# A two-layer graph transformer on one core: sums of squares on TensorE, an int8 product without GpSimd, later loads for the weight rounding, re-laid counts, and expert pieces rounded on ScalarE

## The chip, the core and the metric

The kernel runs on 1 core of one Trainium2 chip. The metric is the device time of one execution in microseconds (us). Five engines take part: PE (TensorE), DVE (VectorE), ACT (ScalarE), POOL (GpSimd) and SP (SyncE), which here only issues DMAs.

## The reference, cut to what matters

```python
xn = _layernorm(x)                                   # x: 1250 nodes x 1024
x = x + gnn0(xn, sparse W) + linear_attention(xn)    # layer 0
x = x + _L0_ffn_ref(_layernorm(x))                   # int8 product
xn = _layernorm(x)
x = x + gcn(xn, edges) + feature_attention(xn)       # layer 1, 16 heads, 256 random features
x = x + experts(_layernorm(x))                       # 8 experts, top 2

def _L0_ffn_ref(lhs, rhs):
    lhs_scale = max|lhs| over a row / 127;  rhs_scale = max|rhs| over a column / 127
    q = clip(round(lhs / lhs_scale)) @ clip(round(rhs / rhs_scale))
    return q * lhs_scale * rhs_scale
def _kernel_features(x, random_matrix):
    return (elu(x @ random_matrix) + 1) / 16
```

`gnn0` multiplies by a 1024x1024 matrix that is summed up from edge weights; `gcn` uses a matrix of counts of the 20000 edges.

## The kernel before, in words

Activations lie transposed in SBUF, `x_t` (tile `xres`): 8 tiles of 128 features by 1254 node columns, in three chunks of 418. A matrix product in float32 is done as three products of rounded halves (`mm3`: high x high at L76, low x high at L77, high x low at L78), so every weight item (128x1024) and every activation is first split into a high half (a cast) and a low half (a subtraction). The program is a row of stages; in each, engines run their own instruction streams and meet at semaphores.

- **lkv, lout** (0 to 518 us): layernorm, keys, values and output of the linear attention. Not touched.
- **out0** (522.6 to 733.6): `product` adds attention times `Wo` to x, one item per output tile; the eviction is L1316 on VectorE. Beside it run two things. `Quantiser` rounds the int8 weights: per item SyncE loads `ffn_rhs` into one of three slots (L1382), VectorE takes column maxima (L1404), TensorE turns and spreads them (L1390, L1396), VectorE scales and rounds, SyncE stores to `rhs_s` (L1386). GpSimd (`last_weights`) adds the last edge weights into `w_flat` (L211) and ten counts into `cnt_flat` (L219), then signals `w_all_added`. SyncE, at the end of its stream, waits for that signal, loads two items of `w_flat` (L1143), and GpSimd adds the other parts to them by accumulating DMAs (L1210).
- **sparse** (733.6 to 872.6): the product with the summed matrix. For each pair of items GpSimd first does its share of counts, then the accumulating DMAs (L1182).
- **ffn8** (872.6 to 1002): `int8_product`. Statistics: VectorE centres a row (L384), ScalarE squares it (L392), VectorE adds pairs (L378), TensorE takes the sum per node by matmuls with one column (`node_sums`, L338). Then VectorE normalises and rounds 24 pieces (L1579 to L1581), TensorE multiplies, ScalarE scales by column, GpSimd scales by node (L1616) and sums columns of the new x for the next mean (L1610), VectorE adds to x (L1586).
- **ln2 and vh** (1004 to 1297.5): the second layernorm (`layernorm`, with `Squares` again and the mean matmuls of `spread_mean`, L403), then values.
- **fa** (1300.8 to 1839): `feature_attention`, eight passes of two heads. A pass has 10 steps j over tokens (TensorE L1975, ScalarE relu and exp L2004/L2006, VectorE L2078, TensorE L1940 sums k features times v), then ScalarE copies that sum (`kv_rows`, L2024), TensorE turns it (`turn_sums`, L1949), and 12 steps x over the q features follow (L1994, L2004/L2006, L2098, L1957). In between, TensorE works off the projections of this and the next pass in steps of three matmuls (`gemm_step`, L76 to L78): 12 of 16 among the j steps, two ahead of `turn_sums`, two behind it. In the same stage 72 pieces of expert weights, 9 a pass, pass through: SyncE loads a piece into one of two slots of `raw` (L1853), POOL casts (L1892) and subtracts (L1894), SyncE stores both halves (L1858, L1859). Two weight items of the stage itself go through the same slots, before the first and the fifth piece of a pass (turns 0 and 5 of 11). A slot is loaded anew when `split` says that its low half is done; POOL may only write the item of turn 5 when the pass's six projection chunks are done (`chunk_done`, 6p+6). After each piece POOL adds one or two counts.
- gcn, out1, route, experts follow, to 2636 us.

`COUNT_SHARES` says how many of the 160 counts each place takes. The order of each engine is the order in which the program is written.

Of the kernel before, what the change touches and what calls it, by code (L numbers as in the profile page):

```python
# [11 lines left out]
P = 128  # L12
N = 1250
D = 1024
KT = D // P
# [65 lines left out]
def gps_kernel(nc, a, out):  # L81
# [27 lines left out]
    with ctx, main:  # L109
# [31 lines left out]
        rhs_s = dram("rhs_s", [KT, P, ITEM])  # L141
# [222 lines left out]
        class Squares:  # L364


            def __init__(self, name):
                self.centred, self.squared = sem(name + "_centred"), sem(name + "_squared")
                self.paired, self.used = sem(name + "_paired"), sem(name + "_squares_summed")
# [4 lines left out]
            def vector(self, dve, mean):  # L374

                def pair(g):
                    dve.wait_ge(self.squared, 2 * g + 2)
                    dve.tensor_tensor(self.row(2 * g), self.row(2 * g), self.row(2 * g + 1), ALU.add).then_inc(self.paired, 1)  # L378

                for g in range(KT // 2):  # L380
                    if g >= 2:
                        dve.wait_ge(self.used, g - 1)
                    for k in (2 * g, 2 * g + 1):
                        dve.tensor_tensor(rows(self.row(k)), rows(x_t[:, k, :]), mean, ALU.subtract).then_inc(self.centred, 1)  # L384
                    if g:
                        pair(g - 1)
                pair(KT // 2 - 1)

            def scalar(self, act):
                for k in range(KT):  # L390
                    act.wait_ge(self.centred, k + 1)
                    act.activation(self.row(k), self.row(k), ACT.Square).then_inc(self.squared, 1)  # L392

            def tensor(self, pe):
                for g in range(KT // 2):
                    pe.wait_ge(self.paired, g + 1)
                    node_sums(pe, 7, self.row(2 * g), first=(g == 0), only=(g == KT // 2 - 1)).then_inc(self.used, 1)
# [9 lines left out]
        def inverse_std(dve, link, squares, rstd, var, std, t, var_in, rooted):  # L407

            dve.wait_ge(squares.used, KT // 2)
# [5 lines left out]
        def layernorm(name, unsummed=()):  # L415
# [46 lines left out]
            def tensor(pe):  # L462
                spread_mean(pe, [sum_row] + [x_t[:, k, :] for k in unsummed]).then_inc(wide, 1)
# [651 lines left out]
        def product(name, items, bias, k_tiles=KT, per=ITEM, parts=1, load=None, prep=None,  # L1115
# [250 lines left out]
        class Quantiser:  # L1366


            def __init__(self):
                name = "rhs"  # L1370
                kept = spare["kept"][:, :, :].rearrange("p a b -> p (a b)")
                self.raw = [kept[:, ITEM * n:ITEM * n + ITEM] for n in range(3)]
                self.whole = kept[:, 3 * ITEM:4 * ITEM]
                self.top, self.diag, self.least = (kept[:, 4 * ITEM + P * n:4 * ITEM + P * n + P] for n in range(3))
                self.raw_in = [sem(f"{name}_raw{n}") for n in range(3)]
# [3 lines left out]
            def load(self, sp, m):  # L1379
                if m >= 3:  # L1380
                    sp.wait_ge(self.done, m - 2)
                sp.dma_start(self.raw[m % 3], a["ffn_rhs"][m]).then_inc(self.raw_in[m % 3], 16)  # L1382
# [18 lines left out]
            def column_tops(self, dve, m):  # L1401
                by_column = self.raw[m % 3].rearrange("p (k f) -> p f k", k=KT)
                dve.wait_ge(self.raw_in[m % 3], 16 * (m // 3 + 1))
# [14 lines left out]
            def round(self, dve, m):  # L1418
                item = self.raw[m % 3]
# [7 lines left out]

# [87 lines left out]
        def int8_product(beside):  # L1515
# [10 lines left out]
            weights_in = sem(name + "_weights_in")  # L1526
# [5 lines left out]
            by_node, added, summed = sem(name + "_scaled_by_node"), sem(name + "_rows_added"), sem(name + "_summed")  # L1532
# [1169 lines left out]
```

## Time and profile before

| | |
|---|---|
| three runs | 2631.27, 2623.73, 2627.73 us (median 2627.73) |
| the profiled execution | 2637.68 us, its span 2635.9 us |
| PE busy | 2193.5 us, 83% of the span |
| DVE busy | 1128.2 us, 43% |
| POOL busy | 1219.9 us, 46% |
| ACT busy | 572.6 us, 22% |
| mean granted TensorE clock | 0.899 of 2.4 GHz |

The span is the time from the first to the last recorded instruction; the device time of the same execution is 1.8 us longer. Busy shares are means over stages with different limits, so the parts below are read stage by stage.

### The profile page before, as it was taken

What the parts mean: (1) busy time and instruction counts of PE and PEld (TensorE: products, weight loads), DVE (VectorE), ACT (ScalarE), POOL (GpSimd) and SP (SyncE); (2) the same over time, 40 slices, a digit from 0 to 9 for tenths busy, and PEclk for the clock granted to TensorE, in tenths of its full rate; (3) what the DMA queues carried; (4) which work ended last, traced back from release to release, by engine and by line L of the source; (5) the groups of instructions that cost most, each with busy time, mean ns of one, the idle gap of its engine ahead of it and who ended that gap; (6) DMA issues with size and microseconds to landing.
All of it is one profiled execution on the core that took longest, in us unless ns stands there. A gap on an engine that the chain in (4) does not pass through costs nothing. (4 is left out here: it accounts for less than half of the span.)

```text
span 2635.9 us, 32081 instructions
## 1 busy us (share of the span) xinstructions
PE 2193.5 (83%) x12447; PEld 1937.4 (74%) x12447; DVE 1128.2 (43%) x1551; ACT 572.6 (22%) x920; POOL 1219.9 (46%) x715
## 2 busy tenths in 40 slices
PE   4999879777387565899999999996798983799997
PEld 4988868577387554899966666662798983789896
DVE  7676847654334594422145555554403104111111
ACT  4212223310010212100043333332101021112221
POOL 2187868433333364544378888887223100111111
PEclk9999989888688676899999999997899965899999
DMA  6654556597654201432166667776612149487963
GB/s 234 240 113 102 106 150 158 65 175 108 144 117 77 64 1 40 139 76 57 27 217 225 221 222 224 239 235 210 248 43 97 57 142 384 128 282 253 317 205 55
DMA packets 253528, 408.35 MB, mean 155 GB/s; under 512 B 145864, under 2 KB 170207, under 8 KB 247011
## 3 DMA queue, kind: packets, MB, share of 16 engines
q1 hardware_dynamic: 80556, 280.01, 30.7%
q0 software_dynamic: 148512, 58.56, 15.0%
q10 hardware_dynamic: 24342, 68.19, 8.4%
q8 instruction: 77, 1.26, 0.2%
q14 instruction: 41, 0.33, 0.0%
HBM read 252.26 MB, written 153.74 MB: 154 GB/s over the span
## 5 line engine op out<-in xcount | busy, mean ns | idle before, releaser
L76 PE MATMUL ps<-rh,wh 128*128 128x418 f32 x1344 | 505.4, 376 | 116.5 <-DVE rl L1470 75.5
L219 POOL DMA_INDIRECT cnt_flat<-edge_counts x160 | 325.6, 2035 | 373.8 <-DMA cnt_flat<-edge_counts 323.4
L77 PE MATMUL ps<-rl,wh 128*128 128x418 f32 x1344 | 482.4, 359 | 0.0
L78 PE MATMUL ps<-rh,wl 128*128 128x418 f32 x1344 | 481.4, 358 | 0.0
L76 PE MATMUL ps<-wh,rh 128*128 128x256 f32 x1280 | 370.0, 289 | 45.8 <-DVE xres L802 23.7
L211 POOL DMA_INDIRECT w_flat<-edge_weights x160 | 336.2, 2101 | 143.7 <-issue 59.0
L76 PEld LDWEIGHTS ps<-rh,wh 128*128 128x128 f32 x1344 | 260.1, 194 | 172.4 <-issue 122.5
L77 PE MATMUL ps<-wl,rh 128*128 128x256 f32 x1280 | 367.2, 287 | 0.0
L78 PE MATMUL ps<-wh,rl 128*128 128x256 f32 x1280 | 367.1, 287 | 0.0
L76 PEld LDWEIGHTS ps<-wh,rh 128*128 128x128 f32 x1280 | 248.8, 194 | 49.0 <-DVE xres L802 25.3
L77 PEld LDWEIGHTS ps<-rl,wh 128*128 128x128 f32 x1344 | 261.1, 194 | 7.3 <-issue 3.6
L78 PEld LDWEIGHTS ps<-rh,wl 128*128 128x128 f32 x1344 | 259.9, 193 | 3.6
L77 PEld LDWEIGHTS ps<-wl,rh 128*128 128x128 f32 x1280 | 248.7, 194 | 0.0
L78 PEld LDWEIGHTS ps<-wh,rl 128*128 128x128 f32 x1280 | 248.3, 194 | 0.0
L1894 POOL TENSOR_TENSOR wl<-raw,wh 128x1024 fp32r<-128x1024 f32 (+2 forms) x88 | 195.8, 2225 | 7.5
L2438 POOL DMA_INDIRECT slot_x<-xn_tok,route_ints x27 | 26.3, 975 | 338.6 <-POOLq L102 166.8
L2004 ACT ACTIVATE fa_scratch<-ps 128x418 f32<-128x418 f32 (+2 forms) x176 | 96.9, 551 | 336.4 <-PE ps L1994 175.0
L76 PE MATMUL ps<-expert_high,slot_x_high 128*128 x432 | 142.8, 331 | 14.3 <-SPq L2431 10.1
L1892 POOL CAST wh<-raw 128x1024 fp32r<-128x1024 f32 (+2 forms) x88 | 141.6, 1609 | 27.8 <-PE ps L78 25.4
L77 PE MATMUL ps<-expert_low,slot_x_high 128*128 x432 | 139.9, 324 | 0.0
L78 PE MATMUL ps<-expert_high,slot_x_low 128*128 x432 | 139.9, 324 | 0.0
L2098 DVE SCALAR_TENSOR_TENSOR fa_scratch<-ps,fa_scratch 128x418 f32<-128x418 f32 x96 | 57.0, 594 | 120.9 <-ACT fa_scratch L2006 119.9
(341 smaller groups left out, 3451.3 us busy)
## 6 DMA issues: line engine op xcount, KB each, us to landing
raw<-moe SPq DMA_DIRECT2D x64, 512.0 KB, 5.2
moe_hi<-wh SPq DMA_DIRECT2D x64, 512.0 KB, 2.6
moe_lo<-wl SPq DMA_DIRECT2D x64, 512.0 KB, 4.1
expert_high<-moe_hi SPq DMA_DIRECT2D x16, 1376.0 KB, 14.6
expert_low<-moe_lo SPq DMA_DIRECT2D x16, 1376.0 KB, 18.6
w_flat<-small_rows POOLq DMA_DIRECT2D x4, 4096.0 KB, 26.7
raw<-w_flat POOLq DMA_DIRECT2D x24, 512.0 KB, 5.7
expert_high<-moe_hi SPq DMA_DIRECT2D x8, 1536.0 KB, 25.0
```

The lines of the kernel that those rows point to most:

```text
L76: pe.matmul(out, lh, rh, start=first, stop=False)
L77: pe.matmul(out, lh, rl, start=False, stop=False)
L78: return pe.matmul(out, ll, rh, start=False, stop=last)
L211: pool.indirect_dma_start(out=w_flat[c][:, :], out_offset=bass.IndirectOffsetOnAxis(ap=self.w_index[:, t:t + 1], axis=0), in_=self.weight[ ...
L219: pool.indirect_dma_start(out=cnt_flat[:, :], out_offset=bass.IndirectOffsetOnAxis(ap=self.c_index[:, t:t + 1], axis=0), in_=self.count[:, ...
L1892: pool.tensor_copy(high, raw[:, at % 2, 0:size]).then_inc(rounded, 1)
L1894: pool.tensor_tensor(low, raw[:, at % 2, 0:size], high.bitcast(F32), ALU.subtract).then_inc(split, 1)
L2004: act.activation(dst, src, ACT.Relu, scale=-1.0).then_inc(relued, 1)
L2098: dve.scalar_tensor_tensor(qf[:, x % 4, :], ps[:, q_bank(x), 0:CH], 0.0, ex[:, x % 3, 0:CH], ALU.max, ALU.add).then_inc(qfeat, 1)
L2438: pool.indirect_dma_start(out=slot_x[:, t % 2, :], out_offset=None, in_=xn_tok[:, :], in_offset=bass.IndirectOffsetOnAxis(ap=to.slot_token ...
```

## The change

Five edits. (1) `rhs_s` is kept in bfloat16 (whole numbers), the `Quantiser` has four slots, its first load waits until all attention rows are ready, and later loads go one item earlier. (2) `Squares` sums on TensorE: 128x128 ones times each squared row (three chunks), one copy of the sum row on ScalarE, ten matmuls that turn it; no pair sums on VectorE. It is used in ffn8 and in ln2. (3) In ffn8 GpSimd only does counts: the scaling by node goes to VectorE, the sums for the next mean to TensorE (`add_to_mean`), the weights are cast from bfloat16 by ScalarE; 5 PSUM banks in place of 8; ln2 loses its mean matmuls. (4) The counts are re-laid. (5) Among the random features ScalarE rounds the high half of all 72 pieces, after the steps j = 1, 3, 5, 7, 9 and x = 1, 4, 7, 10; GpSimd only subtracts.

```diff
             def vector(self, dve, mean):
...
+                for k in range(KT):
+                    if k >= 4:
+                        dve.wait_ge(self.used, k - 3)
+                    dve.tensor_tensor(rows(self.row(k)), rows(x_t[:, k, :]), mean, ALU.subtract).then_inc(self.centred, 1)
             def scalar(self, act):
...
+                act.wait_ge(self.used, KT)
+                act.copy(rows(tmp[0:1, 0, :]), setB[0:1, :, :]).then_inc(self.row_in, 1)
             def tensor(self, pe):
-                for g in range(KT // 2):
-                    pe.wait_ge(self.paired, g + 1)
-                    node_sums(pe, 7, self.row(2 * g), first=(g == 0), only=(g == KT // 2 - 1)).then_inc(self.used, 1)
+                for k in range(KT):
+                    pe.wait_ge(self.squared, k + 1)
+                    for c in range(3):
+                        last = pe.matmul(setB[:, c, :], ones, self.row(k)[:, CH * c:CH * c + CH], start=(k == 0), stop=(k == KT - 1))
+                    last.then_inc(self.used, 1)
+                pe.wait_ge(self.row_in, 1)
+                for j in range(TT):
+                    w = min(P, NT - P * j)
+                    last = pe.matmul(ps[0:w, 7, j:j + 1], tmp[0:1, 0, P * j:P * j + w], ones[0:1, 0:1],
+                                     start=(j == 0), stop=True, skip_group_check=True)
+                last.then_inc(self.turned, 1)
...
-                spread_mean(pe, [sum_row] + [x_t[:, k, :] for k in unsummed]).then_inc(wide, 1)
+                pe.sem_inc(wide, 1)
...
-                        for m in range(3):
-                            quantiser.load(sp, m)
+                        sp.wait_ge(ready, k_tiles)
+                        quantiser.load(sp, 0)
+                        quantiser.load(sp, 1)
                         load(4)
+                        quantiser.load(sp, 2)
                         load(5)
+                        quantiser.load(sp, 3)
...
-                                if n + 2 < KT:
-                                    quantiser.load(sp, n + 2)
+                                if n + 3 < KT:
+                                    quantiser.load(sp, n + 3)
...
                     def add(n):
-                        dve.wait_ge(by_node, n + 1)
+                        dve.wait_ge(scale_kept, 3)
+                        dve.wait_ge(scaled, n + 1)
+                        link(dve.tensor_tensor(moved(n), moved(n), scale_row[:, cols], ALU.mult))
                         dve.tensor_tensor(x_t[:, m, cols], x_t[:, m, cols], moved(n), ALU.add).then_inc(added, 1)
...
                     beside(pool, 0)
-                    for n in range(ALL):
-                        pool.wait_ge(scaled, n + 1)
-                        pool.tensor_tensor(moved(n), moved(n), scale_row[:, columns(n // KT)], ALU.mult).then_inc(by_node, 1)
-                        if n >= 2:
-                            sum_up(n - 2)
...
                     squares.scalar(act)
+                    cast_weights(0, 4)
                     act.wait_ge(var_in, 1)
                     act.activation(std, var, ACT.Sqrt).then_inc(rooted, 1)
+                    cast_weights(4, KT)
...
+                        if n >= 4:
+                            add_to_mean(n - 4)
...
                             size, at = MOE_PIECES[n][2], turn_of(n)
+                            pool.wait_ge(piece_rounded, n + 1)
+                            pool.tensor_tensor(m_low[n % 2][:, 0:size], raw[:, at % 2, 0:size],
+                                               m_high[n % 2][:, 0:size].bitcast(F32), ALU.subtract).then_inc(split, 1)
                             beside(pool, n)
...
+                    def round_piece(n):
+                        size, at = MOE_PIECES[n][2], turn_of(n)
+                        act.wait_ge(raw_in[at % 2], 16 * (at // 2 + 1))
+                        if n >= 2:
+                            act.wait_ge(m_out[n % 2], 32 * (n // 2))
+                        act.copy(m_high[n % 2][:, 0:size], raw[:, at % 2, 0:size]).then_inc(piece_rounded, 1)
...
                             relu_exp(k_ex(w, j), k_bank(w, j), p * ACTS + j + 1)
...
+                            if j in ROUND_AFTER_K:
+                                round_piece(PARTS * p + ROUND_AFTER_K.index(j))
                         act.wait_ge(kv_used, p * TT + TT)
                         act.copy(kv_rows, ps[0:VW, 0, 0:2 * M]).then_inc(kv_moved, 1)
...
-        COUNT_SHARES = {"out0": [2] * 5, "sparse": [0, 0, 0, 4, 0, 4, 0, 4], "ffn8": [12], "vh": [50],
-                        "fa": ([1] * 8 + [2]) * 4 + [1] * 36}
+        COUNT_SHARES = {"out0": [2] * 5, "sparse": [0, 0, 0, 3, 0, 3, 0, 2], "ffn8": [24], "vh": [46], "fa": [1] * 72}
```

What the change does to two queues, row by row. First the DMA stream of SyncE at the head of out0 (`l_o` are the items of Wo, `ffn_rhs` the int8 weights), before:

```order
L1143 DMA raw<-l_o 128x1024 x2
L1382 DMA kept_rows<-ffn_rhs 128x1024 x3
L1143 DMA raw<-l_o 128x1024 x4
L1386 DMA rhs_s<-kept_rows 128x1024
L1382 DMA kept_rows<-ffn_rhs 128x1024
L1386 DMA rhs_s<-kept_rows 128x1024
L1382 DMA kept_rows<-ffn_rhs 128x1024
```

and with the change:

```order
L1144 DMA raw<-l_o 128x1024 x2
L1387 DMA kept_rows<-ffn_rhs 128x1024 x2
L1144 DMA raw<-l_o 128x1024
L1387 DMA kept_rows<-ffn_rhs 128x1024
L1144 DMA raw<-l_o 128x1024
L1387 DMA kept_rows<-ffn_rhs 128x1024
L1144 DMA raw<-l_o 128x1024 x2
L1391 DMA rhs_s<-kept_rows 128x1024
L1387 DMA kept_rows<-ffn_rhs 128x1024
```

The loads of `ffn_rhs` now lie between loads of `l_o`, and the fourth is issued ahead of the first store.

Then ScalarE among the random features, from the step j = 6 of the first pass to its step x = 1; the copy of 65x512 is `kv_rows`. Before:

```order
L2004 ACTIVATE fa_scratch<-ps 128x512
L2006 ACTIVATE fa_scratch<-fa_scratch 128x512
L2004 ACTIVATE fa_scratch<-ps 128x512
L2006 ACTIVATE fa_scratch<-fa_scratch 128x512
L2004 ACTIVATE fa_scratch<-ps 128x512
L2006 ACTIVATE fa_scratch<-fa_scratch 128x512
L2004 ACTIVATE fa_scratch<-ps 98x512
L2006 ACTIVATE fa_scratch<-fa_scratch 98x512
L2024 COPY fa_scratch<-ps 65x512
L2004 ACTIVATE fa_scratch<-ps 128x418
L2006 ACTIVATE fa_scratch<-fa_scratch 128x418
L2004 ACTIVATE fa_scratch<-ps 128x418
```

and with the change, from the cast behind j = 7 to that behind x = 1:

```order
L2028 CAST wh<-raw 128x1024
L2015 ACTIVATE fa_scratch<-ps 128x512
L2017 ACTIVATE fa_scratch<-fa_scratch 128x512
L2015 ACTIVATE fa_scratch<-ps 98x512
L2017 ACTIVATE fa_scratch<-fa_scratch 98x512
L2028 CAST wh<-raw 128x1024
L2044 COPY fa_scratch<-ps 65x512
L2015 ACTIVATE fa_scratch<-ps 128x418
L2017 ACTIVATE fa_scratch<-fa_scratch 128x418
L2015 ACTIVATE fa_scratch<-ps 128x418
L2017 ACTIVATE fa_scratch<-fa_scratch 128x418
L2028 CAST wh<-raw 128x1024
```

A cast of a piece (128x1024, from `raw`) now stands behind every second step, one of them directly ahead of the copy of `kv_rows`.

## Rows read from the trace of the kernel before

**Rows 1.** Busy time by stretch (TensorE clock and DMA share at the end): one pass of the random features.
```profile
1574.00:1637.70 63.70, 60.88 (x277) 40.43 (x278) 33.39 (x48) 25.07 (x45) 52.90 (x31) 1.00 0.68 217
```

**Rows 2.** Waits of VectorE in the output stage: total us, times, longest us.
```profile
DVE kept_rows L1404 <- DMA kept_rows<-ffn_rhs: 53.8, 5, 16.2
```

**Rows 3.** Timeline (start us, length us, operation), end of the output stage: GpSimd and SyncE's queue.
```profile
684.88 1.97 POOL L219 DMA_INDIRECT cnt_flat<-edge_counts  x1 [12.37 <-DMA cnt_flat<-edge_counts]
...
696.75 1.13 SPq L1143 DMA_DIRECT2D raw<-w_flat  x2
...
703.18 1.87 POOL L1210 DMA_DIRECT2D raw<-w_flat  x2 [16.32 <-DMA raw<-w_flat]
712.18 0.86 POOL L1210 DMA_DIRECT2D raw<-w_flat  x1 [7.13 <-DMA raw<-w_flat]
...
717.83 0.86 POOL L1210 DMA_DIRECT2D raw<-w_flat  x1 [2.33 <-DMA raw<-w_flat]
```

**Rows 4.** Timeline of the sparse stage: a count on GpSimd, a late matmul on TensorE.
```profile
774.18 1.97 POOL L219 DMA_INDIRECT cnt_flat<-edge_counts  x1 [1.92 <-DMA cnt_flat<-edge_counts]
...
836.63 0.69 PE L76 MATMUL ps<-rh,wh 128*128 128x418 f32 x1 [7.01 <-issue]
```

**Rows 5.** Timeline, statistics of the int8 stage: VectorE, TensorE, VectorE.
```profile
879.06 4.21 DVE L384 TENSOR_TENSOR tmp<-xres,kept_rows 128x1254 f32<-128x1254 f32 x3 [6.67 <-ACT kept_rows L1624]
...
903.39 8.53 PE L338 MATMUL ps<-cst,tmp 128*128 128x1 f32 x40 [4.31 <-DVE tmp L378]
...
911.96 0.23 DVE L410 TENSOR_SCALAR col<-ps 128x9 f32<-128x9 f32 x2 [2.97 <-PE ps L338]
```

**Rows 6.** Groups of VectorE, product of the int8 stage, 918.9 to 932.1 us.
```profile
L1580 DVE TENSOR_TENSOR tmp<-tmp,kept_rows 128x418 f32<-128x418 f32 x8 | 4.8, 595 | 0.3
...
L1581 DVE TENSOR_SCALAR rh<-tmp 128x418 fp32r<-128x418 f32 x8 | 3.4, 427 | 0.3
```

**Rows 7.** The same groups from 932.1 to 981.6 us.
```profile
L1580 DVE TENSOR_TENSOR tmp<-tmp,kept_rows 128x418 f32<-128x418 f32 x16 | 18.7, 1170 | 0.6
L1581 DVE TENSOR_SCALAR rh<-tmp 128x418 fp32r<-128x418 f32 x17 | 14.5, 854 | 0.6
```

**Rows 8.** Timeline of TensorE, start of the second layernorm.
```profile
1004.06 4.52 PE L403 MATMUL ps<-tmp,cst 128*128 128x418 f32 x6 [9.75 <-PEq L102]
1008.37 2.66 PE L403 MATMUL ps<-xres,cst 128*128 128x418 f32 x6
```

**Rows 9.** Timeline of ScalarE: the cast of one 128x1024 item to high halves, output stage.
```profile
590.43 1.05 ACT L1245 CAST wh<-raw 128x1024 fp32r<-128x1024 f32 x1 [12.93 <-PE ps L78]
```

**Rows 10.** Timeline, random features, last pass: GpSimd and SyncE's queue around one piece.
```profile
1798.11 2.34 POOL L1894 TENSOR_TENSOR wl<-raw,wh 128x1024 fp32r<-128x1024 f32 x1
...
1801.31 4.14 SPq L1853 DMA_DIRECT2D raw<-moe  x2
...
1806.83 1.04 POOL L1892 CAST wh<-raw 128x1024 fp32r<-128x1024 f32 x1 [1.74 <-DMA raw<-moe]
```

**Rows 11.** Timeline of ScalarE in the pass of rows 1.
```profile
1585.22 0.63 ACT L2006 ACTIVATE fa_scratch<-fa_scratch 128x512 f32<-128x512 f32 x1
...
1593.67 0.63 ACT L2006 ACTIVATE fa_scratch<-fa_scratch 128x512 f32<-128x512 f32 x1
...
1600.17 0.58 ACT L2024 COPY fa_scratch<-ps 65x512 f32<-65x512 f32 x1 [1.96 <-PE ps L1940]
...
1609.60 0.52 ACT L2004 ACTIVATE fa_scratch<-ps 128x418 f32<-128x418 f32 x1 [3.82 <-PE ps L1994]
```

**Rows 12.** Timeline of TensorE in the same pass.
```profile
1602.33 0.35 PE L78 MATMUL ps<-rh,wl 128*128 128x418 f32 x1
...
1612.99 1.57 PE L1957 MATMUL ps<-fa_scratch 128*128 128x418 f32 x4
```

**Rows 13.** Timeline of TensorE in the output stage, after a wait.
```profile
606.71 0.77 PE L1396 MATMUL ps<-kept_rows,cst 128*128 128x128 f32 x2 [2.39 <-DVE kept_rows L1426]
...
609.87 0.35 PE L77 MATMUL ps<-rl,wh 128*128 128x418 f32 x1
```

More of the change, by code:

```diff
@@ L413, in inverse_std, with layernorm @@
             newton(dve, link, rstd, var, t)
[L415 removed]
+        def layernorm(name):
             var, rstd, std, t = (col[:, n, :] for n in range(1, 5))
@@ L1371, in __init__ @@
                 kept = spare["kept"][:, :, :].rearrange("p a b -> p (a b)")
[L1372 to L1375, printed above, removed]
+                self.raw = [kept[:, ITEM * n:ITEM * n + ITEM] for n in range(4)]
+                self.whole = kept[:, 4 * ITEM:4 * ITEM + ITEM // 2].bitcast(BF16)
+                at = 4 * ITEM + ITEM // 2
+                self.top, self.diag, self.least = (kept[:, at + P * n:at + P * n + P] for n in range(3))
+                self.raw_in = [sem(f"{name}_raw{n}") for n in range(4)]
                 self.topped, self.turned, self.inverted = sem(name + "_tops"), sem(name + "_turned"), sem(name + "_inverse")
@@ L1379, in load @@
             def load(self, sp, m):
-                if m >= 3:
-                    sp.wait_ge(self.done, m - 2)
-                sp.dma_start(self.raw[m % 3], a["ffn_rhs"][m]).then_inc(self.raw_in[m % 3], 16)
+                if m >= 4:
+                    sp.wait_ge(self.done, m - 3)
+                sp.dma_start(self.raw[m % 4], a["ffn_rhs"][m]).then_inc(self.raw_in[m % 4], 16)
             def store(self, sp, m):
@@ L1418, in round @@
             def round(self, dve, m):
-                item = self.raw[m % 3]
+                item = self.raw[m % 4]
                 wk = item.rearrange("p (k f) -> p k f", k=KT)
@@ L1624, in _, with cast_weights @@
                     act.copy(rows(mean_row), setA).then_inc(mean_kept, 1)
+                    def cast_weights(lo, hi):
+                        for m in range(lo, hi):
+                            act.wait_ge(whole_in[m % 4], 16 * (m // 4 + 1))
+                            act.copy(weights[m], whole[m % 4]).then_inc(weights_cast, 1)
                     squares.scalar(act)
+                    cast_weights(0, 4)
                     act.wait_ge(var_in, 1)
                     act.activation(std, var, ACT.Sqrt).then_inc(rooted, 1)
+                    cast_weights(4, KT)
                     for c in range(3):
@@ L1652, in _, with add_to_mean @@
                     broadcast_chunks(pe, 0, dcolq, scale_in)
-                    pe.wait_ge(weights_in, 16 * KT)
+                    pe.wait_ge(weights_cast, KT)
+                    def add_to_mean(n):
+                        c, m = n // KT, n % KT
+                        if n == 0:
+                            pe.wait_ge(scale_kept, 3)
+                        pe.wait_ge(added, n + 1)
+                        pe.matmul(setA[:, c, :], mean_of, x_t[:, m, columns(c)], start=(m == 0), stop=(m == KT - 1))
                     for n in range(ALL):
@@ L1667, in _ @@
                         last.then_inc(done, 1)
+                        if n >= 4:
+                            add_to_mean(n - 4)
+                    for n in range(ALL - 4, ALL):
+                        add_to_mean(n)
         def node_major(beside, *before):
@@ L1887, in _, with halve @@
                     carried["next"] = 2
-                    def halve(at, high, low):
+                    def halve(at, high, low, item):
                         size = high.shape[-1]
```

68 lines of the change are left out of this document (24 added, 44 removed).

## The prediction

> **What bounds the kernel now.** I read the shares of busy time first: TensorE is busy for 83% of the span, no other engine for half, but every stage has its own limit. So I went by stretches, then by the waits and timelines of each stage that the diff touches. Among the random features one pass of 63.70 us holds 60.88 us of TensorE work at a granted clock of 1.00 [rows 1]: TensorE is the bound, and any wait put into its path costs its full length. GpSimd is busy for 52.90 us of the same pass, beside TensorE and never ahead of it. In the output stage VectorE waits five times, 53.8 us in all, for loads of the int8 weights [rows 2]. Behind it GpSimd issues the last count at 684.88, only then SyncE loads at 696.75 and GpSimd accumulates from 703.18 on [rows 3]. In the sparse stage a count takes 1.97 us and 1.92 us of waiting before it, and TensorE stands still for 7.0 us where an item came late [rows 4]. In the statistics of the int8 stage the sums come out of 40 thin matmul records in 8.53 us, after VectorE's pair sums [rows 5].
>
> What a measurement can tell from no change is about 0.3%, 7.9 us.
>
> **The parts, one by one.**
>
> *Output stage.* Each wait of VectorE goes over to TensorE, since turning and widening stand in its stream. With a fourth slot and loads kept off the attention rows nearly all five go. But the stage ends with GpSimd's and SyncE's chain [rows 3]: the count at 684.88 is done by about 687, and the loads go out at 696.75, so 10 us lie between what `w_all_added` allows and what SyncE does, since its stores of rounded items stand ahead. That is the gain as far as the quantiser gets earlier. The first accumulating round takes 9.0 us (703.18 to 712.18), a later one 5.65 (712.18 to 717.83); rounds that start before the fetch of the next stage's rows gain 3 to 5 more. I take 15 of gain. Bounds: 7 (the chain follows by half) and 25 (all of the wait of 12.4 us ahead of the count as well).
>
> *Sparse stage.* The shares 4, 4, 4 become 3, 3, 2. A count is worth 1.97 + 1.92 = 3.9 us [rows 4], and TensorE waits in two places: 2 x 3.9 = 8. The third pair has no such wait behind it and gives nothing. Bounds 4 and 12.
>
> *Squares, int8 stage.* VectorE centres a row in 4.21 / 3 = 1.40 us [rows 5], ScalarE squares in about the same. The first row is there at 879.06 + 2.8 = 881.9. A row costs TensorE six matmul records (three chunks, two passes each): at 0.69 us on the lower clock [rows 4] 4.2 us, at 0.35 on the upper [rows 12] 2.1 us. One cold row and seven warm ones: 881.9 + 4.2 + 14.7 = 900.8. One copy of the sum row, 1.4. Ten turning matmuls, 20 records of 8.53 / 40 = 0.21 us [rows 5]: 4.3. End 906.5 against 911.96 [rows 5]: 5 us of gain.
>
> *Product, int8 stage.* While GpSimd only counted, VectorE's multiply and rounding took 595 and 427 ns [rows 6]; beside GpSimd's tensor work 1170 and 854 [rows 7]. Without that work: 16 x 0.575 + 17 x 0.427 = 16.5 us less. VectorE gets the scaling by node: 13 x 0.6 = 7.7 more in the same stretch. Net 9, and some 2 at the tail, where GpSimd's last scaling and sum fall away. The stage: 5 + 9 + 2 = 16. The eight weight casts on ScalarE (1.05 each, [rows 9]) are hidden: four lie behind the squares while TensorE still sums, four behind the square root, where VectorE has its Newton steps. If that cover failed, they would cost up to 4. Bounds of the stage 8 and 22.
>
> Twelve more counts stand here: 24 x 3.9 = 94 us within a stage that still lasts some 113. At the sparse stage's pace they are done 19 us ahead of its end, so they cost nothing. The Trainium skill, "SBUF — State Buffer", section "SBUF: two separate sides", says that a DMA issued from GpSimd's queue cannot get its descriptors written while VectorE runs an operation in its two-port mode. By that rule the counts would be held up beside VectorE's rounding, and the sum would be that of rival E.
>
> *Second layernorm.* The twelve mean records, 4.52 + 2.66 = 7.2 us [rows 8], go, since the sums are ready in PSUM, and the squares gain 5 as above: 12. Bounds 7 and 15.
>
> Gains together: 15 + 8 + 16 + 12 = 51 us.
>
> *Random features.* Taken alone the casts fit ScalarE: 1.05 us each [rows 9], where it waits 1.0 us or more after every second step. What doesn't fit is their place. A slot of `raw` is reloaded only when its piece has been cast and subtracted. From the start of one piece's cast to the arrival of the next piece in that slot: cast 1.05, start of the subtraction 0.1, subtraction 2.34 (1798.11 to 1800.45), and until the next piece has come 6.4 (to 1806.83; SyncE stores two halves first and loads at 1801.31) [rows 10]. Sum 9.9 us. So far GpSimd went through the eleven turns of a pass evenly and far behind TensorE's steps. The new program wants piece 1 of a pass behind j = 3, at 1585.85, piece 3 behind j = 7, at 1594.30 [rows 11]: 8.45 us apart in the same slot, so piece 3 comes 1.4 us late. Piece 4 is to go into the slot of piece 3 (turns 4 and 6; turn 5 is an item) and is wanted two steps later, ahead of the copy of `kv_rows`. It can come at 1594.30 + 1.4 + 9.9 = 1605.6, its cast ends at 1606.7, and only then can ScalarE copy `kv_rows`, which now starts at 1600.17 [rows 11]. TensorE waits for that copy in `turn_sums` with two steps of work at most ahead. Less 0.3 of slack: 6.2 us per pass.
>
> Piece 5 waits next. Its slot is free when the item of turn 5 has been halved, and GpSimd may write that item only when the pass's last projection is done, 1602.33 + 0.35 [rows 12], now 6.2 later: 1608.9. Item 3.5 to 4.3 us, load 5.4 to 5.7, cast 1.05: done between 1618.9 and 1620.0. ScalarE wants the step x = 2 at 1609.60 + 6.2 = 1615.8 [rows 11]. It comes 3.1 to 4.2 late, and about 1.6 of that is cover, since TensorE uses the result at 1612.99 [rows 12] and ScalarE and VectorE need 1.7 for it. I take 1.9 per pass.
>
> After a wait TensorE's clock may fall: in the output stage the matmuls behind a wait of 2.39 us ran at the lower level from 606.71 until 609.87 [rows 13], which cost some 1.6 us. I take 1.1, since the pass of rows 1 had granted clock 1.00 through waits of 1 us. Together 9.2 x 8 passes = 74, and 1 more for the last pass, which has no projections beside its q steps: 75 us. Bounds: 38 (piece 4 alone, with a landing 1.4 us shorter, no clock loss: 4.8 x 8) and 94 (a landing and a count more: 7.4 + 2.5 + 1.6, eight times, and 2).
>
> **Sum.** 2637.7 (the profiled execution) - 51 + 75 = 2661.7. That execution is 10 us above the median of the three runs, 2627.7; moved by the same +24, the median becomes 2652.
>
> **The rivals.**
>
> A. *The casts hide wholly.* For it: each fits its gap, and ScalarE is busy for only 25.07 of 63.70 us [rows 1]. Against it: the chain of 9.9 us through a slot [rows 10], six turns of which would have to pass two slots in some 24 us. 2627.7 - 51 = 2577.
>
> B. *The wait is there, but only at piece 4 and at its lower bound.* The mechanism: pieces come sooner since GpSimd no longer casts, item 5 is ready without delay, and TensorE keeps its clock. It decides if a reload takes under 5.1 us from the end of the subtraction; then 8 x 4.8 = 38 of cost is less than 51 of gain. 2627.7 - 51 + 38 = 2615, faster than before. Against it: 6.4 us in rows 10, at a time when the last pass asks for less.
>
> C. *The output stage gains nothing.* Its end hangs on edge weights and counts of GpSimd, whose last count waits 12.37 us for the one before [rows 3]; loads that are bunched later could hold them up. 2652 + 15 = 2667.
>
> D. *TensorE stays on the lower clock in the squares.* Eight rows at 4.2 are 33.6 us in place of 18.9, at two places: 2652 + 2 x 14.7 = 2681. For it: it comes out of a stretch with little work.
>
> E. *Counts outlast the int8 stage.* Each of the 24 waits for a rounding beside it and its successor: if the hold-up is as long as two of the slow roundings [rows 7], 24 x 1.7 = 41 us come on top of 94, 22 more than the stage has: 2674. Against it: while GpSimd counted, VectorE's times were the short ones [rows 6].
>
> **How the numbers follow.** Forecast 0.52 (its own range 2632 to 2671), A 0.07, B 0.16, C 0.11, D 0.06, E 0.03, none of these 0.05. Faster by over 0.3% (below 2619.8): A and most of B, 0.21. Within 0.3%: what is left of B and the low end of the forecast, 0.19. Slower: 0.60. The range for 8 in 10 goes from 2606 (the lower part of B, with the bounds of the gains) to 2678, leaving out A, D and the ends of E.
>
> **What would show it.** Right: the features' stage lasts some 75 us longer than its 539, and ScalarE shows two waits for `raw` per pass, ahead of the cast behind j = 9 (about 6 us) and of that behind x = 1, TensorE one of 6 us ahead of `turn_sums`. In the int8 stage VectorE's multiply stands at about 595 ns throughout, the second layernorm has no L403 matmuls, the first statistics end 5 us sooner. VectorE's waits for `ffn_rhs` are nearly gone. Wrong: a features' stage within 20 us of before, or statistics that end later than before.

## The result, and the profile after

The changed kernel takes 2667.57 us (median of 4 runs, 2665.1 to 2675.31), the kernel before 2629.5 (4 runs): ratio 1.0153, 95% interval 1.0126 to 1.018. It is 38 us slower. The forecast was 2652, range 2606 to 2678. The profiled execution of the change has a span of 2665.2 us, 29.3 more than that of before.

To see where the time went I cut both spans at the same points of the program: first matmul of the output stage, first matmul of the sparse stage, first centred row, end of the first statistics (VectorE's `var`, L410 before, L411 after), first centred row and `var` of the second layernorm, SyncE's first load of the features, first matmul behind them (L320). "Again" is a second trace of the kernel before and "even" a variant; both come below.

| stretch, us | before | before, again | change | even places |
|---|---|---|---|---|
| up to the output stage | 528.0 | 523.8 | 525.2 | 522.1 |
| output stage | 208.6 | 201.0 | 188.5 | 186.9 |
| sparse stage | 142.5 | 141.4 | 136.7 | 135.0 |
| int8 statistics | 32.9 | 32.9 | 27.0 | 25.2 |
| int8 product and second mean | 99.1 | 98.9 | 83.5 | 85.0 |
| second statistics | 33.3 | 33.3 | 25.1 | 27.0 |
| rest of layernorm, values | 254.5 | 256.4 | 253.9 | 254.2 |
| random features | 545.0 | 545.3 | 636.4 | 544.9 |
| all behind them | 792.1 | 788.2 | 788.9 | 791.5 |

All of the loss is in the random features: 91.4 us. The other stretches gain. The views that answer to the rows ahead of the prediction follow. First the stretches of the change, one pass of the features and their whole stage (columns as in [rows 1]):

```profile
1485.40:1560.50 75.10, 66.10 (x277) 42.73 (x278) 33.34 (x48) 33.02 (x54) 44.78 (x23) 0.91 0.62 198
1239.90:1876.20 636.30, 527.90 (x2208) 341.87 (x2208) 267.51 (x376) 265.02 (x433) 356.23 (x176) 0.90 0.58 187
```

The same stage in the kernel before:

```profile
1298.80:1843.80 545.00, 497.89 (x2208) 325.73 (x2208) 267.58 (x376) 201.90 (x361) 434.69 (x252) 0.97 0.68 219
```

The stage has TensorE busy for 527.90 us where it was 497.89, for the same 2208 records, and idle for 108.4 where it was 47.1. So the loss has two parts that add up to it: 61.3 us more of waiting, and 30.0 us for the same matmuls at a lower clock. A pass takes 75.1 us, TensorE works in it for 66.10 where it was 60.88 [rows 1], at a granted clock of 0.91 where it was 1.00. ScalarE in this pass, the casts L2028 and the copy of `kv_rows` (L2044):

```profile
1503.69 1.04 ACT L2028 CAST wh<-raw 128x1024 fp32r<-128x1024 f32 x1 [1.98 <-DMA raw<-moe]
...
1507.85 1.04 ACT L2028 CAST wh<-raw 128x1024 fp32r<-128x1024 f32 x1 [0.82 <-DMA raw<-moe]
...
1519.86 1.04 ACT L2028 CAST wh<-raw 128x1024 fp32r<-128x1024 f32 x1 [5.62 <-DMA raw<-moe]
1520.81 0.57 ACT L2044 COPY fa_scratch<-ps 65x512 f32<-65x512 f32 x1
...
1531.58 1.05 ACT L2028 CAST wh<-raw 128x1024 fp32r<-128x1024 f32 x1 [3.37 <-DMA raw<-moe]
```

These answer to [rows 11]. The copy comes 35.4 us behind the pass's start at 1485.4, where it was 26.1 (1574.07 to 1600.17), and the rest of the pass takes 2.1 us more than before. Piece 2 is cast at 1503.69, after a wait of 1.98 us for its load, piece 3 at 1507.85, piece 4 only at 1519.86 after 5.62 us of waiting for its load, and the copy stands right behind it. At 1531.58 piece 5 waits another 3.37. GpSimd and SyncE's queue between the two casts:

```profile
1509.20 2.00 POOL L219 DMA_INDIRECT cnt_flat<-edge_counts  x1 [0.19 <-issue]
1510.41 3.17 POOL L1921 TENSOR_TENSOR wl<-raw,wh 128x1024 fp32r<-128x1024 f32 x1
...
1513.61 0.32 SPq L1867 DMA_DIRECT2D moe_hi<-wh  x1
...
1514.45 13.80 SPq L1862 DMA_DIRECT2D raw<-moe  x2
```

This is the reload chain: piece 3's cast is over at 1508.9, but a count (1509.20) goes first, then the subtraction (1510.41, for 3.17 us where [rows 10] had 2.34), stores at 1513.61, the load at 1514.45, and the piece is there 5.4 us later. TensorE behind the copy, in time:

```profile
1521.43 0.70 PE L1960 MATMUL ps<-cst,fa_scratch 65*128 65x65 f32 x4 [4.13 <-ACT fa_scratch L2044]
...
1522.38 0.55 PE L77 MATMUL ps<-rl,wh 128*128 128x418 f32 x1
...
1526.71 0.35 PE L78 MATMUL ps<-rh,wl 128*128 128x418 f32 x1
```

`turn_sums` waits 4.13 us for the copy, and the matmuls behind it have records of 0.55 us, those of the lower level (1.2 GHz), until the 0.35 of the upper (2.4 GHz) is back at 1526.71. The same happened once before in this pass, behind a wait of 2.47 us at 1506.74 for a k step that stood behind the late cast of piece 2 (1503.69); the stretch behind it (columns as in [rows 1], granted clock 0.50):

```profile
1506.70:1512.00 5.30, 5.26 (x14) 2.33 (x16) 1.36 (x2) 2.61 (x4) 5.11 (x3) 0.50 0.53 174
```

So each of the two waits is paid for again in the five us behind it. Where TensorE waits over the whole stage (total us, times, longest us), before; L1940 sums k features times v, L1957 is the sum of the q steps:

```profile
PE ps L1940 <- DVE fa_scratch L2078: 13.8, 24, 0.9
PE ps L1957 <- DVE fa_scratch L2098: 13.2, 8, 1.9
```

and with the change, where these two are L1951 and L1968, and L1960 is `turn_sums`:

```profile
PE ps L1960 <- ACT fa_scratch L2044: 45.1, 8, 6.7
PE ps L1951 <- DVE fa_scratch L2100: 28.5, 21, 2.9
PE ps L1968 <- DVE fa_scratch L2120: 14.1, 10, 2.0
```

The waits ahead of the copy have grown by 59.8 us (45.1 and 14.7), those of the q steps behind it by 0.9. The int8 statistics in time, TensorE's sums, its turning matmuls and VectorE's first use of them:

```profile
853.19 19.27 PE L391 MATMUL ps<-tmp,cst 128*128 128x418 f32 x48 [4.07 <-ACT tmp L383]
873.75 3.58 PE L396 MATMUL ps<-cst,tmp 1*128 1x1 f32 x20 [1.28 <-ACT tmp L385]
...
877.36 0.23 DVE L411 TENSOR_SCALAR col<-ps 128x9 f32<-128x9 f32 x2 [7.58 <-PE ps L396]
```

It is the order of [rows 5], without pair sums. TensorE's granted clock was 0.67 from 853 to 860 us and 1.00 from there to 872.5. VectorE's groups of the int8 product, from 877 to 960 us, and then two of the last counts of that stage in time:

```profile
L1587 DVE TENSOR_TENSOR tmp<-tmp,kept_rows 128x418 f32<-128x418 f32 x24 | 14.3, 595 | 0.8
L1594 DVE TENSOR_TENSOR tmp<-tmp,kept_rows 128x418 f32<-128x418 f32 x24 | 14.1, 588 | 6.5 <-ACT tmp L1636 6.5
...
L1588 DVE TENSOR_SCALAR rh<-tmp 128x418 fp32r<-128x418 f32 x24 | 10.2, 425 | 0.8
```

```profile
938.28 2.12 POOL L219 DMA_INDIRECT cnt_flat<-edge_counts  x1 [1.88 <-DMA cnt_flat<-edge_counts]
942.40 2.00 POOL L219 DMA_INDIRECT cnt_flat<-edge_counts  x1 [2.00 <-DMA cnt_flat<-edge_counts]
```

VectorE's multiply (L1587) and rounding (L1588) stand at 595 and 425 ns in all 24 places, against 1170 and 854 [rows 7]. The scaling by node (L1594) costs 588. Last, the output stage. VectorE's waits for the int8 weights there:

```profile
DVE kept_rows L1409 <- DMA kept_rows<-ffn_rhs: 6.7, 2, 4.8
```

The waits of [rows 2] are down to 6.7 us. The end of its chain in time, SyncE's queue and GpSimd:

```profile
674.49 0.86 SPq L1144 DMA_DIRECT2D raw<-w_flat  x2
...
679.90 1.87 POOL L1214 DMA_DIRECT2D raw<-w_flat  x2 [6.93 <-DMA raw<-w_flat]
689.31 0.86 POOL L1214 DMA_DIRECT2D raw<-w_flat  x1 [7.54 <-DMA raw<-w_flat]
```

The loads go out at 674.49, 22 us sooner than in [rows 3] (19.5 us counted from the stage's first matmul), but the first accumulating round takes 9.4 us as before: the 3 to 5 us that I gave it did not come.

### The profile page after: what moved, and what is told of

Read it like the earlier page. It is cut to its first block and busy times, and to the rows that moved or that the text cites. A ratio compares the mean times of both kernels' runs of the same rounds, so it can differ in the third digit from the quotient of the medians.

```text
span 2665.2 us, 32163 instructions
## 1 busy us (share of the span) xinstructions
PE 2230.7 (84%) x12459; PEld 1942.3 (73%) x12459; DVE 1109.1 (42%) x1567; ACT 645.5 (24%) x1002; POOL 1092.9 (41%) x598
## 5 line engine op out<-in xcount | busy, mean ns | idle before, releaser
L76 PEld LDWEIGHTS ps<-wh,rh 128*128 128x128 f32 x1280 | 249.1, 195 | 47.5 <-DVE xres L803 23.9
L1921 POOL TENSOR_TENSOR wl<-raw,wh 128x1024 fp32r<-128x1024 f32 (+1 forms) x72 | 172.6, 2397 | 123.7 <-ACT wh L2028 123.7
L1951 PE MATMUL ps<-fa_scratch,xres 128*65 128x256 f32 (+1 forms) x320 | 89.8, 405 | 28.7 <-DVE fa_scratch L2100 28.5
## 6 DMA issues: line engine op xcount, KB each, us to landing
expert_high<-moe_hi SPq DMA_DIRECT2D x8, 1536.0 KB, 25.1
```

What stands on the lines that cost most here:

```text
L76: pe.matmul(out, lh, rh, start=first, stop=False)
L1921: pool.tensor_tensor(m_low[n % 2][:, 0:size], raw[:, at % 2, 0:size], m_high[n % 2][:, 0:size].bitcast(F32), ALU.subtract).then_inc(split, 1)
L1951: last = pe.matmul(ps[0:VW, 0, M * h:M * h + M], v4[0:w, j, 2 * p + h, :], kf[0:w, j % 3, M * h:M * h + M], start=(j == 0 and h == 0), sto ...
```

## The experiments

Theory 1: the loss is the reload chain of a slot of `raw`, which the places of the casts don't leave time for; the rest of the change is a gain. Its rival: ScalarE's casts themselves cost time. Theory 1a adds that GpSimd's counts lengthen the chain.

**e1_fa_of_before.** The function of the random features as before, all else as in the change.

```diff
-                            pool.wait_ge(piece_rounded, n + 1)
...
+                            halve(turn_of(n), m_high[n % 2][:, 0:size], m_low[n % 2][:, 0:size])
                             beside(pool, n)
...
-                            if j in ROUND_AFTER_K:
-                                round_piece(PARTS * p + ROUND_AFTER_K.index(j))
```

> All of the change except the random features, where GpSimd casts and subtracts as before (with one count a piece). Theory 1 (the loss is all in the random features, about 91 us of stage time by the two traces, and the other parts gain about 59): 2570 us, within 10. Rival (the other parts gain only while something in the features pays for it, or the clock differs): above 2600.

Measured 2576.22 us, ratio to before 0.9829 (0.9798 to 0.986). The features' stage is 544.7. So the other four edits together gain 47 to 53 us (the kernel before measured 2622.8 beside this run and 2629.5 beside the change), and the fifth costs 91.

**e2_even_places.** The whole change, with other places for the casts.

```diff
-            ROUND_AFTER_K, ROUND_AFTER_Q = (1, 3, 5, 7, 9), (1, 4, 7, 10)
+            ROUND_AFTER_K, ROUND_AFTER_Q = (2, 4, 7), (3, 5, 7, 9, 11)
...
                         act.copy(kv_rows, ps[0:VW, 0, 0:2 * M]).then_inc(kv_moved, 1)
+                        round_piece(PARTS * p + len(ROUND_AFTER_K))
...
-                                round_piece(PARTS * p + len(ROUND_AFTER_K) + ROUND_AFTER_Q.index(x))
+                                round_piece(PARTS * p + len(ROUND_AFTER_K) + 1 + ROUND_AFTER_Q.index(x))
```

> The whole change, but the pieces are rounded behind j = 2, 4, 7, behind the copy of kv_rows, and behind x = 3, 5, 7, 9, 11: about 9 to 10 us apart for each slot. Theory 1 (the loss is the reload chain of a slot, not the casts): the waits for raw are gone, the features' stage is back near 539 us, 2570 us in all, at most 2590. Rival (the casts themselves cost ScalarE's and TensorE's time, or slow GpSimd's subtractions): 2630 or more.

Measured 2576.44 us, ratio 0.9826 (0.9797 to 0.9855). Its stage of features as one stretch:

```profile
1235.40:1780.30 544.90, 498.14 (x2209) 325.72 (x2209) 267.51 (x376) 265.12 (x433) 355.96 (x176) 0.97 0.68 219
```

and ScalarE's waits in it (total us, times, longest us):

```profile
ACT fa_scratch L2015 <- PE ps L2005: 137.7, 48, 4.2
ACT fa_scratch L2015 <- PE ps L1986: 134.7, 57, 48.9
ACT fa_scratch L2044 <- PE ps L1951: 15.7, 8, 2.0
```

Not one wait for `raw` is listed, the clock is back at 0.97, and TensorE's busy time is that of before. ScalarE is busy for 265 us where it was 202, and it costs nothing. The rival falls: the casts are free, their places were the loss. Nor do they gain anything: the 79 us of work that GpSimd lost in this stage (434.7 to 356.0) had been hidden.

**e3_counts_in_q.** No counts behind pieces 0 to 3 of a pass, two each behind pieces 4 to 7, one behind piece 8.

```diff
-        "fa": [1] * 72}
+        "fa": [0, 0, 0, 0, 2, 2, 2, 2, 1] * 8}
```

> The whole change, but the nine counts of a pass stand behind its pieces 4 to 8 (2, 2, 2, 2, 1), none behind pieces 0 to 3. Theory 1a (a count stands ahead of a subtraction in GpSimd's queue for 1.2 us and makes it 0.8 us longer, and both add to the chain): the wait ahead of kv_rows is shorter by 2 to 4 us per pass, 2635 to 2652 us in all. Rival 1b (counts are hidden in the wait for the cast): 2667 as with the change.

Measured 2722.73 us, ratio 1.0381 (1.035 to 1.0412): 55 slower than the change, against both. Of the local part only the link came out: from the cast of piece 3 to that of piece 4, 10.14 us in place of 12.01. The wait ahead of `kv_rows` did not get shorter in this pass, 6.57 us against 5.62. And the second of two counts waits for the first, and the next subtraction stands behind both. GpSimd and then ScalarE's casts in time:

```profile
1484.91 2.00 POOL L219 DMA_INDIRECT cnt_flat<-edge_counts  x1 [4.72 <-DMA cnt_flat<-edge_counts]
1486.13 3.19 POOL L1921 TENSOR_TENSOR wl<-raw,wh 128x1024 fp32r<-128x1024 f32 x1
...
1513.54 1.04 ACT L2028 CAST wh<-raw 128x1024 fp32r<-128x1024 f32 x1 [8.64 <-DMA raw<-moe]
...
1529.25 1.04 ACT L2028 CAST wh<-raw 128x1024 fp32r<-128x1024 f32 x1 [0.83 <-DMA raw<-moe]
...
1539.39 1.04 ACT L2028 CAST wh<-raw 128x1024 fp32r<-128x1024 f32 x1 [6.57 <-DMA raw<-moe]
```

The queue waits 4.72 us at 1484.91 for the count before and only then subtracts; the same comes back behind the next pieces, and ScalarE waits 8.64 us for its piece at 1513.54. All in all its waits for `raw` are 187.1 us where they were 104.9. Counts delay the chain in whose link they stand, wherever that is.

**e4_only_fa.** The fifth edit alone on the kernel before (what the diff of e1 takes out is put into the kernel before, whose counts stay).

> The kernel before with the rounding on ScalarE among the random features alone. Theory 1: slower by the 91 us of the stage, 2720 us, within 10. Rival (part of the loss comes from the re-laid counts or the other parts): 2700 or less.

Measured 2712.95 us, ratio 1.0344 (1.0304 to 1.0384): 83 to 90 slower than before by the two medians of before. The features' stage is 641.0, 96 longer. The edit costs about the same without the others.

**e5_no_counts_fa.** The change without counts among the features; 72 of the 160 groups of edges are not counted.

```diff
-        "fa": [1] * 72}
+        "fa": [0] * 72}
...
-                    pool.wait_ge(c_added, 16 * ET)
+                    pool.wait_ge(c_added, 16 * (ET - 72))
```

> The whole change, with the 72 counts among the random features left out (so the count matrix is incomplete). Theory 1a (a count in GpSimd's queue lengthens each link of a slot's chain): from the cast of piece 3 to that of piece 4 it is 9.9 us in place of 12.0, the pass 66 to 73 us in place of 75.4, 2590 to 2650 us in all. Rival 1b (the chain is as long without counts, since transfers set it): 2667 us.

Measured 2647.97 us, ratio 1.0069 (1.0049 to 1.0089): 20 less than the change, inside theory 1a's span, at its upper end. The stage is 616.4, 71 more than before. One link in time, cast, subtraction, next cast in the slot:

```profile
1501.45 1.04 ACT L2028 CAST wh<-raw 128x1024 fp32r<-128x1024 f32 x1 [0.62 <-DMA raw<-moe]
...
1502.64 2.35 POOL L1921 TENSOR_TENSOR wl<-raw,wh 128x1024 fp32r<-128x1024 f32 x1 [1.62 <-ACT wh L2028]
...
1511.99 1.04 ACT L2028 CAST wh<-raw 128x1024 fp32r<-128x1024 f32 x1 [5.25 <-DMA raw<-moe]
```

The subtraction follows the cast at once and takes 2.35 us, and the link is 10.54 us long, not 12.01. So about 71 us are the chain itself and 20 the counts in it. The stage as one stretch, and TensorE's waits in it:

```profile
1240.70:1857.10 616.40, 521.33 (x2208) 337.02 (x2209) 267.52 (x376) 265.13 (x433) 211.31 (x104) 0.93 0.55 193
```

```profile
PE ps L1960 <- ACT fa_scratch L2044: 34.8, 8, 5.9
PE ps L1951 <- DVE fa_scratch L2100: 26.5, 23, 3.1
PE ps L1968 <- DVE fa_scratch L2120: 13.4, 9, 1.9
```

Without counts the waits ahead of the copy are 47.5 us above those of before, those of the q steps 0.2, and TensorE is busy for 23.4 us more.

**e6_piece4_later.** The cast ahead of `kv_rows` (piece 4) goes to x = 1; to make room, piece 5's goes from x = 1 to x = 3 and piece 6's from x = 4 to x = 5.

```diff
-            ROUND_AFTER_K, ROUND_AFTER_Q = (1, 3, 5, 7, 9), (1, 4, 7, 10)
+            ROUND_AFTER_K, ROUND_AFTER_Q = (1, 3, 5, 7), (1, 3, 5, 7, 10)
```

> The whole change, but the cast ahead of the copy of kv_rows is gone: places j = 1, 3, 5, 7 and x = 1, 3, 5, 7, 10. Theory 1 (most of the loss is the one wait ahead of kv_rows): 2590 to 2615 us, with waits for raw left behind x = 1 and x = 3. Rival (the chain is over-subscribed anyway and the wait only moves to the next cast with the same cost): 2640 or more.

Measured 2592.97 us, ratio 0.9857 (0.9826 to 0.9888). The stage is 568.6, and ScalarE's waits for `raw` are 22.6 us in all, where they were 104.9 (total us, times, longest us):

```profile
ACT wh L2028 <- DMA raw<-moe: 22.6, 19, 2.4
```

They now lie ahead of pieces 2 and 3, among the k steps, and not behind x = 1 and x = 3 as expected. Moving three of the nine casts of a pass gives back 68 of the 91 us of the stage.

**e7_loads_of_before.** Even places, with three slots of the quantiser and its loads where they were; bfloat16 stays.

```diff
-                        sp.wait_ge(ready, k_tiles)
-                        quantiser.load(sp, 0)
-                        quantiser.load(sp, 1)
+                        for m in range(3):
+                            quantiser.load(sp, m)
...
```

> The version with even places, with the quantiser's loads and three slots as before (its rows still stored in bfloat16). Theory (the output stage's gain of 20 us comes from the loads' order and the fourth slot): 15 to 20 us slower than with even places, 2591 to 2597. Rival (it comes from the halved stores and from the end of the weights' chain): within 5 us of 2576.

Measured 2580.27 us, ratio 0.9824 (0.9796 to 0.9851), 4 us above even places, within the rival's 5. The output stage is 189.2. The order of the loads and the fourth slot, which I had credited, are worth 2 us or so in this trace. VectorE still waits 24.6 us for `ffn_rhs`.

**e11_before_again.** The kernel before, unchanged.

> The kernel before once more, for a second trace of its output stage (the third with that stage's code of before, after only_fa and int8_of_before). Theory 2 (the stage of before varies from execution to execution with its loads of the int8 weights, and the first trace shows a long one): 190 to 202 us from its first matmul to the next stage's, waits for ffn_rhs of 25 to 45 us. Rival (208 us and 54 us of waits are its usual length, and the gain of 20 us is real): 205 us or more.

One run, 2622.88 us. Its output stage is 201.0, as theory 2 had it. With `only_fa` and `int8_of_before` (below), whose code of that stage is that of before too, there are four traces of it: 208.6 us (the first), 201.0 (before again), 200.8 (`int8_of_before`) and 190.6 (`only_fa`). The waits for `ffn_rhs` in before again:

```profile
DVE kept_rows L1404 <- DMA kept_rows<-ffn_rhs: 44.1, 5, 10.8
```

the same in only_fa:

```profile
DVE kept_rows L1404 <- DMA kept_rows<-ffn_rhs: 27.8, 5, 12.4
```

and in int8_of_before:

```profile
DVE kept_rows L1405 <- DMA kept_rows<-ffn_rhs: 44.1, 5, 11.1
```

They go with the length of the stage (53.8 us in [rows 2] with 208.6). With the change's code the stage was between 184.9 and 188.5 in nine traces, those of the variants among them. So the gain is 12 to 14 us on average (200.3 against some 187), and the first trace of before showed a long one. How much of it is the edit's stays open: with the loads of before and only the halved stores left (e7) the stage was 189.2 us with 24.6 of waits, which is close to `only_fa`, 190.6 with 27.8, where nothing of the edit is left.

**e8_counts_of_before.** Even places, with the counts as before.

```diff
-        COUNT_SHARES = {"out0": [2] * 5, "sparse": [0, 0, 0, 3, 0, 3, 0, 2], "ffn8": [24], "vh": [46], "fa": [1] * 72}
+        COUNT_SHARES = {"out0": [2] * 5, "sparse": [0, 0, 0, 4, 0, 4, 0, 4], "ffn8": [12], "vh": [50],
+                        "fa": ([1] * 8 + [2]) * 4 + [1] * 36}
```

> The version with even places, with the counts' shares of before. Theory: 6 to 10 us slower, 2582 to 2586, in the sparse stage. Rival (the counts are covered there): 2576.

Measured 2590.31 us, ratio 0.9858 (0.9833 to 0.9882): 14 slower than even places, more than expected. By the trace the sparse stage costs 6.6 of it, as foreseen, and the features 9.8, not foreseen: behind the last piece of each of the first four passes there are two counts, and ScalarE waits for `raw` again. Its row among the waits:

```profile
ACT wh L2028 <- DMA raw<-moe: 8.4, 4, 3.7
```

The product of the int8 stage is 3.4 shorter, in this one trace.

**e9_squares_of_before.** Even places, with the class `Squares` of before.

```diff
...
-            dve.wait_ge(squares.turned, 1)
+            dve.wait_ge(squares.used, KT // 2)
```

> The version with even places, with the sums of squares of before (pair sums on VectorE, thin matmuls) in both stages. Theory: 6 us slower at each of the two places, 2586 to 2590 in all. Rival (TensorE's new sums gain nothing, as it runs on the lower clock there): 2576.

Measured 2586.71 us, ratio 0.9849 (0.9826 to 0.9872): 10 slower than even places. By the traces the two statistics take 32.9 and 34.8 us where they were 25.2 and 27.0, 15.5 in all. TensorE's granted clock was 0.50 through all of the first, against 0.76 in the change.

**e10_int8_of_before.** Even places, with the quantiser, the int8 product and the second mean of before; 24 counts stay ahead of GpSimd's scaling.

```diff
...
                     beside(pool, 0)
+                    pool.wait_ge(scale_kept, 3)
+                    for n in range(ALL):
+                        pool.wait_ge(scaled, n + 1)
+                        pool.tensor_tensor(moved(n), moved(n), scale_row[:, columns(n // KT)], ALU.mult).then_inc(by_node, 1)
...
```

> The version with even places, with the int8 product, the quantiser and its loads, and the mean sums of before; only the squares and the counts are new. Theory: the output stage costs 20 us, the product and the second mean 18 us: 2610 to 2616. Rival (the 24 counts beside GpSimd's tensor work in the int8 stage cost more than both parts, so the parts hang together): 2625 or more.

Measured 2648.52 us, ratio 1.0081 (1.0055 to 1.0106): 72 slower than even places, the rival. The product lasts 146.6 us, not 85. GpSimd in time:

```profile
956.38 1.99 POOL L219 DMA_INDIRECT cnt_flat<-edge_counts  x1 [2.00 <-DMA cnt_flat<-edge_counts]
957.59 3.78 POOL L1617 TENSOR_TENSOR tmp<-tmp,kept_rows 128x418 f32<-128x418 f32 x3
```

and VectorE's wait for it (total us, times, longest us):

```profile
DVE xres L1587 <- POOL tmp L1617: 54.5, 9, 46.8
```

The last count goes out at 956.38, the first scaling at 957.59. Twice the counts are only possible because GpSimd has no tensor work there. The parts hang together, and the single worth of the product's edit is not given by this run.

**e12_fewer_counts_int8.** Even places, with twelve counts moved from the int8 stage to the values.

```diff
-        "ffn8": [24], "vh": [46]
+        "ffn8": [12], "vh": [58]
```

> The version with even places, with 12 counts in the int8 stage in place of 24 and 58 in place of 46 beside the values. By the traces of even_places and counts_of_before the 12 additional counts cost 3.4 us of the int8 product, and 50 beside the values were free. Theory: 3 us faster than even places, 2573. Rival (58 counts outlast the values' stage of 254 us at about 4 us each, or delay its weights): 2580 or more.

Measured 2606.92 us, ratio 0.9926 (0.9903 to 0.9949): the rival again. The product is 84.1, no shorter than with 24 counts (85.0), so the 3.4 us seen in counts_of_before were not the counts' alone. And the values' stage cannot hold 58; it lasts 287.8 us where it was 254.2. A late count on GpSimd, where with even places the next stage has begun at 1235.4:

```profile
1254.89 1.99 POOL L219 DMA_INDIRECT cnt_flat<-edge_counts  x1 [1.79 <-DMA cnt_flat<-edge_counts]
```

At some 4 us each they last beyond it. TensorE, in the next stage:

```profile
PE ps L76 <- DMA small_rows<-rm: 37.1, 1, 37.1
```

It waits 37.1 us for that stage's first load. With 46 the last one is issued at 1216.84, 18 us ahead of the stage's end.

The best of the versions are even places and e1, 2576 us both: 1.7% faster than before (0.980 to 0.986 for either), 91 us faster than the change.

## Why the prediction came out, and where it missed

The sign, the place and the main wait were as forecast, and the time of 2667.6 lies in the range; the forecast of +24 us fell short of +38, and inside the random features two of its terms missed in opposite directions. By its own steps:

- *Output stage, 15.* The traces give 20.1 against the first trace, 12.5 against the second, 12 to 14 on average. The size is right, the reason is not shown: I gave it to the fourth slot and the order of the loads, and with both undone (e7) the time stayed. That leaves the stores of half the size, or the pace of the loads, which differs between executions of the same code; which of them was not tried. The waits did go, 53.8 to 6.7 us.
- *Sparse stage, 8.* 5.8 us by the traces and 6.6 by e8, within the bounds of 4 to 12.
- *Squares, 5 at each place.* 5.9 and 8.2 in the traces; e9 says 10 for both. The arithmetic holds: 48 records in 19.27 us where I had 18.9. TensorE did come up to the upper clock within them (1.00 from 860 us on), so rival D fell.
- *Product and second mean, 11 + 7.* 15.6 in the traces; no run separates the two. VectorE's two times fell exactly as the two stretches of before said. The counts end 16 us ahead of the stage (19 foreseen). The Trainium skill, "SBUF — State Buffer", section "SBUF: two separate sides", says that a DMA from GpSimd's queue cannot get its descriptors written while VectorE runs an operation in its two-port mode. The rows show no such hold-up: counts of 2.12 and 2.00 us beside VectorE's roundings, on average 4.1 us apart in the product, against 4.2 beside the values with even places. Whether VectorE's operations ran in that mode no view shows.
- *Gains together, 51.* 47 to 53 by e1.
- *Random features, 75.* 91 measured. This is the term that was mis-sized. The places were as named: ScalarE waits for `raw` at piece 4 ahead of `kv_rows` and at piece 5 behind x = 1, and TensorE at `turn_sums`. (Ahead of them I had piece 3 late by 1.4 us; in the pass shown piece 2 waited 1.98 and piece 3 0.82.) But its parts came out unevenly. Without counts (e5), which is what the sum describes, the waits ahead of the copy cost 47.5 us where I had 8 x 6.2 = 50. The wait for piece 5, 8 x 1.9 = 15 in the sum, cost TensorE nothing: its waits in the q steps went from 13.2 to 13.4 us. The lower clock cost 23.4 us where I had 8 x 1.1 = 9. So the 71 us of e5 lie near the 75 in part by luck: the term for piece 5 is too high by the 15 us by which the clock is too low. What I left out of the sum, and had only in its upper bound, were GpSimd's counts. It takes its queue in order: the count goes ahead of the subtraction (1.2 us), and the subtraction then takes 3.17 us in place of 2.35. With counts the link was 12.0 us and without them 10.5, not 9.9, and they add 20 us to the stage, 13 of waiting and 7 of lower clock. The clock term with them is 30 us, 3.8 a pass. In the pass shown the lower level came twice, behind the wait at `turn_sums` and behind the one at the k steps, where I had it once.

Rival A (casts hide) came true in another program: with even places they hide wholly. Rival B needed a reload in under 5.1 us from the end of the subtraction; it took 6.3 (1513.58 to 1519.86), and 7.0 in e5. Rivals C and E did not happen. That the time is rival C's 2667 to the microsecond is chance: the output stage was shorter in every trace of the change, and the missing microseconds were among the features.

## What to carry to other kernels

When work moves to an idle engine, price the cycle of the buffer that it works on, not the engine's free time: here 1 us casts fitted every gap and cost 91 us, since two slots were asked to turn in 8.4 and 3.9 us where a reload takes 10 to 12. Before fixing places by hand, write the wished times of each slot beside the length of its cycle, with everything that stands ahead in the queues (the counts, the stores). Price the lower clock together with the waits: here 61 us of waiting brought 30 us of slower matmuls. And where a stage's length hangs on transfers, read a second trace before taking its waits as the gain.

## What the hardware showed beyond that

- A GpSimd tensor operation issued right behind an indirect DMA (a count) takes about 0.8 us longer, whatever its length: subtractions of 3.15 to 3.19 us against 2.35 and, for a short piece, 1.83 against 1.01; casts of 1.82 to 1.86 against 1.04.
- The same code of the output stage took 190.6 to 208.6 us in four traces, with 27.8 to 53.8 us of waits for `ffn_rhs`.
- Among the random features one long wait a pass (4.13 us at `turn_sums` in the pass shown) and shorter ones (2.47 us) brought TensorE's granted clock from 0.97 to 0.90 and its busy time from 497.9 to 527.9 us for the same matmuls.
